# Two-block graph transformer on 3,125 nodes and 50,000 edges: the second edge sort is binned inside the aggregations and permuted by indirect DMAs

## The edit

The second sort no longer calls `place` before the first aggregation. There VectorE only forms the values that are moved (`edge_values`), and the counting per tile goes into the first aggregation (`edge_count`), one tile for every 16 chunks. `starts` for the second sort follows the first dense layer, and the mask, scan and predicated copy of a tile go into the second aggregation (`edge_bin`, `edge_scan`, `edge_place`). The 400 columns of one-hot work on VectorE, ScalarE and TensorE beside the chunks are gone. Instead, after the second aggregation VectorE makes an address for each edge, and GpSimd issues 400 indirect DMAs, each of which writes 125 single values to a table in DRAM that was filled with zeros; in GpSimd's instructions they stand behind the second gather and ahead of the next four barriers. SyncE reads the table back ahead of the stage that makes `hall`, and `moved(1)` turns it into indices after that stage's tiles.

```diff
+        slots1 = dram("slots1", (P * SLOTS, 1))
...
+        bin1, mask1, scan1, pos1 = (WA[0:EP, 10368 + 400 * k:10768 + 400 * k] for k in range(4))
+        moved1 = [WA[:, 10368 + SLOTS * k:10368 + SLOTS * (k + 1)] for k in range(4)]
...
+            sp.wait_ge(consts, 6)
+            sp.dma_start(slots1.rearrange("(p c) a -> p (c a)", c=SLOTS), zeros[:, 0:SLOTS]).then_inc(slots_zeroed, 16)
...
+            sp.wait_ge(slot_stored, 16 * EC)
+            sp.dma_start(LOC[1][:, :], slots1.rearrange("(p c) a -> p (c a)", c=SLOTS)).then_inc(slots_loaded, 16)
             hall_v = hall.rearrange("(r n) d -> n r d", n=N)
...
             gather(1, table1[:, :], D)
+            pool.wait_ge(slots_zeroed, 16)
+            pool.wait_ge(edge_addressed, 1)
+            for c in range(EC):
+                pool.indirect_dma_start(out=slots1, out_offset=bass.IndirectOffsetOnAxis(ap=IDX[1][0:EP, c:c + 1], axis=0),
+                                        in_=LOC[1][0:EP, c:c + 1], in_offset=None).then_inc(slot_stored, 16)
             for _ in range(4):
                 barrier()
             gather(2, hall[:, :], D)
...
+            def edge_values():
+
+                key, other = edges[1][0:EP, :], edges[0][0:EP, :]
+                g = [a[0:EP, :] for a in tmpi]
+                f = [a[0:EP, :] for a in tmpf]
+                st.did(dve.tensor_scalar(g[0], key, 7, None, ALU.logical_shift_right))
+                st.did(dve.tensor_scalar(g[1], key, P - 1, None, ALU.bitwise_and))
+                st.link(dve.scalar_tensor_tensor(f[0], edges[2][0:EP, :], float(N), other, ALU.mult, ALU.add))
+                st.did(dve.tensor_copy(bin1, g[0]))
+                st.did(dve.tensor_copy(f[2], g[1]))
+                st.link(dve.tensor_scalar(f[1], f[0], 1.0, float(P), ALU.add, ALU.mult))
+                st.did(dve.tensor_tensor(LOC[1][0:EP, 0:EC], f[1], f[2], ALU.add))
+
+            def edge_count(t, s):
+                dve.tensor_scalar(mask1, bin1, iota[0:EP, ds(t, 1)], 0.0, ALU.is_equal, ALU.add, accum_out=cnt[0:EP, ds(t, 1)])
+
+            def edge_bin(t, s):
+                dve.tensor_scalar(mask1, bin1, iota[0:EP, ds(t, 1)], None, ALU.is_equal).then_inc(edge_binned, 1)
+
+            def edge_scan(t, s):
+                wait_alone(dve, edge_binned, t + 1)
+                dve.tensor_tensor_scan(scan1, mask1, zeros[0:EP, 0:EC], small[0:EP, ds(t + 160, 1)], ALU.add, ALU.add
+                                       ).then_inc(edge_scanned, 1)
+
+            def edge_place(t, s):
+                wait_alone(dve, edge_scanned, t + 1)
+                dve.copy_predicated(pos1, mask1.bitcast(I32), scan1)
+
+            def edge_address():
+
+                g = [a.bitcast(I32) for a in (scan1, mask1, bin1)]
+                dve.wait_ge(edge_scanned, NT)
+                st.wait()
+                dve.drain().then_inc(edge_binned, 1)
+                dve.wait_ge(edge_binned, NT + 1)
+                st.link(dve.tensor_copy(g[0], pos1))
+                st.did(dve.tensor_scalar(g[1], g[0], P - 1, None, ALU.bitwise_and))
+                st.link(dve.tensor_scalar(g[2], g[0], 7, None, ALU.logical_shift_right))
+                dve.scalar_tensor_tensor(IDX[1][0:EP, 0:EC], g[1], float(SLOTS), g[2], ALU.mult, ALU.add).then_inc(edge_addressed, 1)
...
-            def moved(n, bank_hi, bank_lo):
-
-                dve.wait_ge(perm_done, n + 1)
-                hif, lof, vf = RA[:, 3500:3500 + SLOTS], RA[:, 3916:3916 + SLOTS], RA[:, 4332:4332 + SLOTS]
-                vi, ri, li = (RA[:, 4748 + SLOTS * k:4748 + SLOTS * (k + 1)].bitcast(I32) for k in range(3))
-                st.link(dve.tensor_copy(lof, bank_lo[:, 0:SLOTS]))
-                st.link(dve.scalar_tensor_tensor(vf, bank_hi[:, 0:SLOTS], 2048.0, lof, ALU.mult, ALU.add))
+            def moved(n, room):
+
+                hif, vi, ri, li = room[0], *(a.bitcast(I32) for a in room[1:4])
+                if n == 0:
+                    lof, vf = room[4], room[5]
+                    dve.wait_ge(perm_done, 1)
+                    st.link(dve.tensor_copy(lof, bank[3][:, 0:SLOTS]))
+                    st.link(dve.scalar_tensor_tensor(vf, bank[2][:, 0:SLOTS], 2048.0, lof, ALU.mult, ALU.add))
+                else:
+                    vf = LOC[1][:, :]
+                    dve.wait_ge(slots_loaded, 16)
                 st.link(dve.tensor_copy(vi, vf))
...
-            place(0)
+            place()
             with dve.Fori(0, EC // (COLS * ROUNDS)) as i:
                 for m in range(COLS * ROUNDS):
                     c, s = i * (COLS * ROUNDS), m % COLS
-                    column(0, c + m, c + (m + 1), permA[s], permR[s], s in SHARED)
-            moved(0, bank[2], bank[3])
+                    column(c + m, c + (m + 1), permA[s], permR[s], s in SHARED)
+            moved(0, [RA[:, 3500 + SLOTS * k:3500 + SLOTS * (k + 1)] for k in range(6)])
             for q in range(CH // PART):
                 indices(0, 0, q)
-            place(1)
+            edge_values()
...
-                        if layer < 2 and s % 2 and not (layer == 1 and here == 1):
-
-                            c = i * CPT + (C0 * layer + s // 2)
-                            column(1, c, c + (EC + COLS - HCOLS + 1), permA1[s // 2 % HCOLS], permR1[s // 2 % HCOLS], True)
...
-            aggregate(0, AGG, DS, DS, [0, 1], {6: kv_bias, 9: k_feature})
+            aggregate(0, AGG, DS, DS, [0, 1], {6: kv_bias, 9: k_feature, 12: edge_count})
...
             st.did(dve.memset(AGG[:, :], 0.0))
             barrier()
-            barrier()
-            aggregate(1, AGG, DS, D, [0, 1], {3: q_bias, 5: q_feature, 9: q_normalise, 14: q_out})
-            moved(1, bank[6], bank[7])
+            starts(1, NT, SLOTS)
+            st.did(dve.tensor_scalar(TIL[1][:, :], bank[1][:, 0:SLOTS], float(D), None, ALU.mult))
+            st.did(dve.memset(pos1, 0.0))
+            barrier()
+            aggregate(1, AGG, DS, D, [0, 1], {1: edge_bin, 3: q_bias, 5: q_feature, 7: edge_scan, 9: q_normalise,
+                                               11: edge_place, 14: q_out})
+            edge_address()
             barrier()
             dense(1)
...
+            moved(1, moved1)
...
-                            m = s // 2
-                            c = i * CPT + (C0 * layer + m)
-                            done = c + (EC // COLS * len(SHARED) + 1)
-                            distance(1, c, done, away[m % 2])
-                            places(1, c, c + (EC + COLS - HCOLS + 1), done, permA1[m % HCOLS], away[m % 2])
...
-            for n in range(2):
-                starts(n, EP, NT, SLOTS)
-                if n == 0:
-
-                    pe.wait_ge(perm_ready, 1)
-                    close(2, start=True, stop=False)
-                    with pe.Fori(0, EC // (COLS * ROUNDS)) as i:
-                        for m in range(COLS * ROUNDS):
-                            u, s = divmod(m, COLS)
-                            shared = i * (len(SHARED) * ROUNDS) + (u * len(SHARED) + SHARED.index(s) + 1) if s in SHARED else None
-                            column(i * (COLS * ROUNDS) + m, 2, permA[s], permR[s], shared)
-                    close(2, start=False, stop=True).then_inc(perm_done, 1)
+            starts(0, EP, NT, SLOTS)
+            pe.wait_ge(perm_ready, 1)
+            close(2, start=True, stop=False)
+            with pe.Fori(0, EC // (COLS * ROUNDS)) as i:
+                for m in range(COLS * ROUNDS):
+                    u, s = divmod(m, COLS)
+                    shared = i * (len(SHARED) * ROUNDS) + (u * len(SHARED) + SHARED.index(s) + 1) if s in SHARED else None
+                    column(i * (COLS * ROUNDS) + m, 2, permA[s], permR[s], shared)
+            close(2, start=False, stop=True).then_inc(perm_done, 1)
...
-                            if s > 1:
-                                m = s // 2 - 1
-                                column(i * CPT + (EC + C0 * layer + m), 6, permA1[m % HCOLS], permR1[m % HCOLS],
-                                       i * CPT + (EC // COLS * len(SHARED) + C0 * layer + m + 1))
...
             dense(0)
             barrier()
+            starts(1, EP, NT, SLOTS)
             barrier()
             aggregate(1, D, [0, 1], {0: q_T, 2: q_products, 7: q_kv, 11: q_outT, 13: q_out})
-            close(6, start=False, stop=True).then_inc(perm_done, 1)
             barrier()
             dense(1)
```

More of the change, by code:

```diff
@@ L42 @@
 COLS = 5
-HCOLS = 2
 SHARED = (1, 3)
 ROUNDS = 2
-CPT = 16
-C0 = TURNS * CPT
-assert TURNS == NT // 2 + 1 and EC - C0 == (TURNS - 1) * CPT
+assert TURNS == NT // 2 + 1
 TOP = 2
@@ L230, in program @@
         scan = [AGG[:, 800:1200], AGG[:, 1200:1600], IDX[1][:, 0:EC].bitcast(F32)]
+        bin1, mask1, scan1, pos1 = (WA[0:EP, 10368 + 400 * k:10768 + 400 * k] for k in range(4))
+        moved1 = [WA[:, 10368 + SLOTS * k:10368 + SLOTS * (k + 1)] for k in range(4)]
         tmpi = [AGG[:, 1600 + 400 * i:2000 + 400 * i].bitcast(I32) for i in range(5)]
```

(54 more changed lines are left out.)

## The computation

```python
xn = _layernorm(x, axis=-1)
# _L0_gnn_ref: twice  neigh = segment_sum(vals * x[dst], src), vals = 1/degree of src; relu(concat(x, neigh) @ W.T + b)
x = x + _L0_gnn_ref(xn, src, dst, L0_gnn_W0, L0_gnn_b0, L0_gnn_W1, L0_gnn_b1) + _L0_mix_ref(xn[None], ...)[0]
x = x + _L0_ffn_ref(_layernorm(x, axis=-1)[None], ...)[0]
xn = _layernorm(x, axis=-1)
# _L1_gnn_ref, edge_index = (src, dst), 8 relations:
#   h_all = jnp.einsum('ni,roi->rno', node_repr, weight)
#   msgs = h_all[edge_types, src]
#   messages = jax.ops.segment_sum(msgs, dst, num_segments=3125); messages + bias
x = x + _L1_gnn_ref(xn, L1_gnn_weight, L1_gnn_bias, edge_index, edge_type_8) + _L1_mix_ref(xn[None], ...)[0]
x = x + _L1_ffn_ref(_layernorm(x, axis=-1)[None], ...)[0]      # top 2 of 8 experts
```

## The kernel as it stood

| | |
|---|---|
| time, median of 3 | 3430.72 us (3430.51 to 3430.73) |
| span of the profiled execution | 3435.3 us |
| PE busy | 2751.1 us (80%) |
| DVE busy | 1766.8 us (51%) |
| ACT busy | 1167.9 us (34%) |
| POOL busy | 1295.6 us (38%) |
| gathers at L503, POOL busy | 796.9 us (832 of them), 394.7 us (416) |

### One profiled run, no edit

One profiled execution on the slowest core, in us unless ns is written; L12 is line 12 of the kernel. 1 busy time (PEld: TensorE's weight loads), 2 busy tenths in 40 slices (PEclk: granted clock), 3 DMA queues, 4 the chain that ended last, 5 costly groups with the idle time before them and its releaser, 6 DMA issues. The chain is left out here.

```text
span 3435.3 us, 50749 instructions
## 1 busy us (share of the span) xinstructions
PE 2751.1 (80%) x9903; PEld 1558.3 (45%) x9904; DVE 1766.8 (51%) x5727; ACT 1167.9 (34%) x2690; POOL 1295.6 (38%) x1368
## 2 busy tenths in 40 slices
PE   0894687777968888879999999899888778758990
PEld 0221344444644444446555565544444334346660
DVE  7999876666257767743212222333355555453222
ACT  1893465555235555512333323333200000021220
POOL 0003377777047777730000000000077777702215
PEclk9997799999889999989999999999977777758995
DMA  3001133334133333351000000122233333461213
GB/s 120 0 0 50 53 105 106 106 105 105 15 98 104 105 104 104 104 129 49 0 0 0 0 0 0 50 86 98 69 105 104 105 104 105 100 181 48 63 56 118
DMA packets 136135, 253.90 MB, mean 74 GB/s; under 512 B 25418, under 2 KB 89179, under 8 KB 135835
## 3 DMA queue, kind: packets, MB, share of 16 engines
q0 software_dynamic: 64992, 178.41, 19.5%
q1 hardware_dynamic: 71099, 74.99, 6.5%
HBM read 207.28 MB, written 46.02 MB: 74 GB/s over the span
## 5 line engine op out<-in xcount | busy, mean ns | idle before, releaser
L1414 PE MATMUL bank<-WA 128*128 128x256 f32 (+1 forms) x2496 | 922.4, 464 | 325.4 <-DVE WA L726 123.4
L503 POOL DMA_INDIRECT WA<-table,idxb x832 | 796.9, 958 | 702.9 <-DVE idxb L586 452.1
L503 POOL DMA_INDIRECT WA<-hall,idxb x416 | 394.7, 949 | 1109.4 <-DVE idxb L586 983.1
L1414 PEld LDWEIGHTS bank<-WA 128*128 128x128 f32 x2496 | 441.4, 213 | 755.6 <-DVE WA L726 418.6
L748 DVE TENSOR_TENSOR AGG<-AGG,bank 128x258 f32 (+1 forms) x832 | 350.4, 421 | 325.4 <-PE bank L1414 316.3
L1302 PE MATMUL bank<-RA 125*128 125x416 f16 x1600 | 394.0, 345 | 46.9 <-DVE RA L678 34.5
L726 DVE TENSOR_SCALAR WA<-iota,LOC 128x128 f32<-128x128 f32 x1248 | 386.9, 313 | 0.2
L748 DVE TENSOR_TENSOR X<-X,bank 128x256 f32 x416 | 175.2, 421 | 253.6 <-PE bank L1414 244.9
L1201 ACT ACTIVATE RA<-bank,sc 128x512 f32<-128x512 f32 (+1 forms) x224 | 163.6, 732 | 364.3 <-PE bank L1490 239.8
L1085 ACT ACTIVATE RA<-RA,WA,IDX 125x128 f16<-125x128 f16 x400 | 197.1, 493 | 208.5 <-PE bank L1302 138.8
L874 DVE SCALAR_TENSOR_TENSOR X<-bank,RA,X 128x256 f32 (+1 forms) x200 | 83.5, 478 | 355.6 <-PE bank L1508 355.6
(11 more groups left out here) (298 smaller groups left out, 3261.7 us busy)
## 6 DMA issues: line engine op xcount, KB each, us to landing
hall<-RA SPq DMA_DIRECT2D x24, 1024.0 KB, 4.4
WA<-table,idxb POOLq DMA_INDIRECT x832, 2.8
WA<-in_L_ffn_W SPq DMA_DIRECT2D x16, 512.0 KB
ys<-RA SPq DMA_DIRECT2D x56, 128.0 KB, 1.7
WA<-hall,idxb POOLq DMA_INDIRECT x416, 2.8
table<-XN SPq DMA_DIRECT2D x2, 3200.0 KB, 13.2
WA<-in_L_ffn_W SPq DMA_DIRECT2D x16, 256.0 KB
table<-XN SPq DMA_DIRECT2D x1, 3250.0 KB, 11.4
```

The lines of the kernel that those rows point to most:

```text
L503: pool.indirect_dma_start(out=ring[:, s, 0:cols], out_offset=None, in_=table, in_offset=bass.IndirectOffsetOnAxis(ap=idxb[:, s:s + 1], axis=0)
L1414: pe.matmul(bank[banks[s % len(banks)]][:, 0:cols], hot[:, s % HOTS, :], ring[:, s, 0:cols], start=True, stop=True).then_inc(summed, 1)
```

## Forecast, written ahead of the run

GpSimd was taken to set the pace in the aggregations, with the scatters uncovered on the path. Sum: 3430.7 - 48 (earlier first aggregation) + 501 (400 scatters) = 3884 us, range 3820 to 3960; slower 0.96.

## On the chip

Change in run time: +16.6%.

The changed kernel takes 4001.35 us (median of 4 runs, 4000.64 to 4001.82) against 3430.72 us; the ratio is 1.1664, 95% interval 1.1649 to 1.1678. It is 571 us slower, and outside the range of 3820 to 3960 us.

What follows compares the result with a forecast made beforehand.

Steps and rivals of the forecast that it cites:

- That nothing covers the scatters: At the barrier ahead of the dense layer: scatters wait for addresses until the second aggregation ends, adding 501 us on the path.
- What is won ahead of them: First aggregation: without the second sort's placing GpSimd never pauses, so the last gather starts at 818.5, 48 us saved.
- That the removed columns are worth little: In the aggregations' chunks: GpSimd sets the pace, so removing the 400 columns should hardly shorten them.
- The cost of a scatter: GpSimd's 400 scatters: 0.95 + 0.30 us each, as the gathers, from building 125 descriptors and not the bytes; 501 us.
- the dear case: GpSimd's scatters: 1.5 us each if the small writes hold the queue, giving 3983 us; no chance stated.

## Looking back

### Why the prediction named the right loss and missed its size

**The main cause.** GpSimd issues the 400 scatters ahead of its part in a barrier for which all engines wait, and the scatters wait for addresses that exist only at the end of the stage before. So 616.4 us of GpSimd's issuing stand alone on the path: VectorE ends at 1468.12 us and goes on at 2084.53. With the scatters widened to 128 rows and moved two barriers on, into the feed-forward stage, the kernel took 3392.0 us in place of 4001.4, 1.1% under the kernel before; beside that only the table in DRAM grew by the padding, and three short VectorE operations were added. With the scatters moved alone, with their 125 rows, it took 3434.1 us.

**That nothing covers the scatters: right.** The prediction had them alone on the path and read it from two things, the place of the scatters in GpSimd's instructions and a wait of 0.22 us on GpSimd's queue at that barrier in the kernel before. A wait of 0.22 us costs nothing where it stands, but it shows who takes part; in the changed kernel the same wait is 616.41 us.

**What is won ahead of them: right.** The prediction said 48 us, because GpSimd would no longer pause behind its first ring of 32 gathers, though VectorE comes to its memset there 59.8 us sooner. Measured were 46.8 us at the last gather of the first aggregation and 48.7 at the end of the second. In the kernel before GpSimd had stood still for 44.2 us, and the 14 gathers ahead of that had taken 1.12 us each in place of 0.95, 2.4 us more; the rest of the 59.8 had been covered by its first ring of gathers.

**That the removed columns are worth little: nearly right.** With the columns taken out of the kernel before and nothing else changed, the third aggregation began 12 us sooner, 0.36%, where the prediction had them as hardly anything. The changed kernel, with counting and scans beside its chunks instead, took 525 us from the first to the last gather of the second aggregation, against 523 before. In the changed kernel TensorE's matmul of the chunks even grew slower: its granted clock averages 0.91 of 2.4 GHz over 1000 to 1400 us, with TensorE busy for 298 us of them, where it was 0.99 with 327 us before. The groups by line within 1000:1400 us, before and after:

```profile
L1414 PE MATMUL bank<-WA 128*128 128x256 f32 x640 | 204.3, 407 | 61.8 <-issue 24.1 <-DVE WA L726 24.0 <-DMA WA<-table,idxb 8.8
```

```profile
L1455 PE MATMUL bank<-WA 128*128 128x256 f32 x635 | 220.3, 442 | 101.8 <-DVE WA L775 37.2 <-DMA WA<-table,idxb 27.5 <-issue 23.5
```

A matmul went from 407 to 442 ns, and TensorE's idle time ahead of it still grew from 61.8 to 101.8 us in the same 400 us: GpSimd's gathers, one in 1.26 us in both kernels, set the pace.

**The cost of a scatter: wrong, and nearly the whole of the miss.** The prediction took 1.25 us from gathers of 128 rows, by the argument that the cost is the building of the descriptors (the entries that tell the DMA engines what to move) and not the bytes, and took 125 rows to be as good as 128 without a reason; 400 of them made 501 us (400 * 1.25 is 500; its rows give 1.253). They take 1.18 + 0.30 us, and after every 39 there is a pause of 2.1 us more: 612.4 us from the first to the last start. That is some 113 us of the 117 that the forecast was off: 400 * 0.23 = 92 us are the duration and 10 * 2.1 = 21 us the pauses. The term was mis-sized; no term was missing. The first half of the argument held: 4 bytes and 1 KB cost the same, and so do scatter and gather to within 25 ns. The second half failed: blocks of indirect DMAs added to the changed kernel took 1178 to 1193 ns with 125 rows and 944 to 971 ns with 128, for either direction and size. The three rows fewer make the issue dearer, by a fifth to a quarter. Widened to 128 rows in place, the same scatters took 0.97 us, and the kernel 3906.3 us, 95 us less; that is the greater part of the miss, undone by three rows of padding.

The trace shows how the work was cut: sixteen data packets of 100 bytes, 25 values each, for a DMA of 125 rows, and sixteen of 32 bytes, 8 values each, for one of 128. The Trainium skill, on the page "DMA: Bandwidth & Descriptors", section "Why a DMA increments its semaphore by 16 and not by 1", says that a DMA is spread over the largest number of engines up to 16 that divides the slowest dimension of both its sides. By that rule 125 rows go to 5 engines with 25 rows each, and 128 rows to 16 with 8. The trace agrees: with rows of 1 KB, a DMA of 125 rows had five shares of 25 rows and one of 128 had sixteen of 8. It shows more: the eleven other shares of the DMA of 125 rows were 25 surplus values of 4 bytes each. With single values, then, 400 values were moved where 125 were asked for, and 128 where 128 were. It fits that this surplus makes the issue dearer, but it is not shown: no run separates it from other effects of the number of rows.

The range of 3820 to 3960 us was drawn about a cost carried over from another shape. The prediction named 1.5 us a scatter as the dear case, with 3983 us for it, and gave small writes as its reason. The measured mean was 1.53 us, so that case came to pass, for another reason (writes of 1 KB with 125 rows cost as much), and the range should have held it.

**The pauses: a count fits them, and its nature is open.** They come behind every 39th scatter of 125 rows and, where the scatters were widened, behind every 113th of 128. Suppose that each DMA takes one place more in a queue than its share has values: 25 + 1 with 125 rows, 8 + 1 with 128. Then 39 * 26 = 1014 and 113 * 9 = 1017, and the next DMA would pass 1024. The seven blocks added to the changed kernel bear this out. If the count runs on from block to block and starts anew wherever the next DMA would pass 1024, it gives pauses behind the 39th and 78th DMA of the first block (125 rows), none in the second (128), behind the 9th of the third (125), the 24th of the fourth (128), the 33rd and 72nd of the fifth (125), none in the sixth (128) and behind the 3rd of the seventh (125). The trace has these seven and no other. So a store of about 1024 places (all the positions together fit 1022 to 1025) is worked out from where the pauses stand; no view shows it. Two things stay open. The count must have started anew at the first of the blocks, ten scatters behind the last pause, where only a short index instruction of GpSimd (IOTA) stands between. And the gathers of the aggregations, 416 of 128 rows in a loop, have no such pause.

### What to carry to other kernels

Work given to an idle engine is hidden only from the moment its inputs exist to the next barrier in that engine's own order; write down both times before calling it free, and then hold its length against the stage: here 615 us of scatters stuck out of a stage of 572 by 43, and 517 us didn't. A cost per instruction may be carried from one row of a profile to another use only with its shape: give indirect DMAs 128 rows, padded with rows that go to spare addresses if need be, since 125 cost a fifth to a quarter more to issue here. When an engine with the longest busy time is relieved and the pace stays, look for the one with no waits, here GpSimd with nothing but its 0.30 us between gathers.

### What the runs showed of the hardware

- An indirect DMA of 125 rows kept GpSimd 1.18 to 1.19 us, one of 128 rows 0.94 to 0.97 us, for 4 bytes or 1 KB a row; 0.30 us more pass to the next, pauses apart. An exception: 14 gathers of 128 rows in the first ring of the kernel before took 1.12 us each and came one every 1.43 us, in step with VectorE's pairs of scan and predicated copy, one pair every 1.43 us.
- An indirect DMA of 125 rows was cut into five shares of 25 rows and eleven of 25 surplus values of 4 bytes, one of 128 rows into sixteen shares of 8.
- Back to back in unrolled code, GpSimd paused for 2.1 us behind every 39th indirect DMA of 125 rows and for 2.7 us behind every 113th of 128 rows.
- The gathers of 1 KB rows that all read one and the same row filled the DMA engines to 96% at 79 GB/s and landed 39.6 us after issue; with rows spread over the table the same gathers moved 105 GB/s at 37% and landed after 2.8 us.
- 400 indirect DMAs beside the feed-forward stage left its length as it was, 552.6 us of activations against 553.5.
